# Layer 1 of a two-layer graph attention kernel: a ring of three PSUM banks, two bursts of value products, two key buffers

## The chip, the cores and the metric

The kernel runs on one core of a Trainium2 chip. The metric is the device time in microseconds (us) of one execution; lower is better. Five engines work from queues of their own and wait for each other through semaphores: TensorE (PE in the rows, PEld for its weight loads), VectorE (DVE), ScalarE (ACT), GpSimd (POOL) and SyncE (SP), which here issues the DMAs. TensorE writes to PSUM, eight banks of 512 fp32 columns on 128 partitions; VectorE and ScalarE read it.

## The reference

Two layers over 8 graphs of 2048 nodes with 128 features. Layer 0 is a graph attention with four edge kinds and a residual layer norm. The change touches layer 1 alone:

```python
def _L1_gnn_ref(x, adj, in_proj_w, in_proj_b, out_w, out_b):
    mask = jnp.where(adj[0] == 0, jnp.float32(NEG), jnp.float32(0.0))
    qkv = x @ in_proj_w.T + in_proj_b
    q, k, v = jnp.split(qkv, 3, axis=-1)          # 4 heads of 32
...
    scores = jnp.einsum('bhnd,bhmd->bhnm', q, k) / jnp.sqrt(jnp.float32(D))
    scores = scores + mask[None, None]
    attn = jax.nn.softmax(scores, axis=-1)
    out = jnp.einsum('bhnm,bhmd->bhnd', attn, v)
    out = out.transpose(0, 2, 1, 3).reshape(B, N, E)
    return out @ out_w.T + out_b
...
x = _layernorm(x + _L1_gnn_ref(...), axis=-1)
```

## The kernel before

Layer 0 leaves in DRAM what layer 1 needs: queries and keys as stacks of three 32-row parts, values and x, and a mask as bf16 values to add. Layer 1 works through 128 tiles of 128 nodes (16 to a graph). In the code `i` is the tile, `p` is i modulo 2, `b` the graph, `h` one of 4 heads and `g` one of 4 groups of 512 neighbours (4 blocks of 128).

For each tile and head TensorE makes scores against all 2048 neighbours in two halves of two matmuls (`score`), into four PSUM banks. VectorE adds the mask, takes the maximum of each half (`masked`) and negates it (`negate`). ScalarE takes the exponential of the whole row in place and sums it (`probabilities`). TensorE transposes the result in 16 blocks of 128 x 128, four to a group (`turn`), into one of two PSUM banks; ScalarE copies groups 0, 2 and 3 of each head out to `pt`, VectorE group 1 (`copy_blocks`, by the table `COPIES`). When all four heads of a tile are turned, its value products follow: for each of 16 blocks and each head one matmul with 32 columns of weights, so that the four heads stand side by side in the 128 output partitions of one bank (`values`); an fp32 product takes two passes, so a group of 16 products is x32 in the rows. The output is not yet divided by the row sums: VectorE inverts these (`invert`), widens them to 32 columns a head, TensorE turns them (`turn_wide`), ScalarE copies them out (`copy_inv`) and VectorE multiplies (`divide`). TensorE then projects with the output weights (`project`), and VectorE adds the residual and normalises (`add_residual` to `finish_norm`), with a power on GpSimd. The turned reciprocals and the projection share an eighth bank, `misc`.

Each engine's order is written out by hand. TensorE runs through a tile head by head: groups 0 and 1 of the head turned, half the scores of the head two ahead, group 2, the other half, group 3, and then one group of the value products of the tile before. So there are four bursts of products in a tile. The projection stands behind the second burst, and belongs to the tile two back. A turn waits for the copy that last used its bank, two turns back.

SyncE's queue holds the DMAs of a tile in a fixed order: the store of a finished tile, x for the residual, the queries of the next tile head by head (three loads each; a head's buffer is free when the head has been scored), a mask. There is one buffer for keys: the keys of the next graph (12 loads of 256 KB) stand between the query loads of a graph's last tile, each head behind the query load that waits for that head's last scores.

## Time and profile before

| what | value |
|---|---|
| median of 3 runs | 3288.72 us (3288.29 to 3289.68) |
| profiled execution, its own time | 3288.41 us |
| its span, first to last instruction | 3286.5 us |
| granted TensorE clock, mean over the span | 0.992 |
| PE busy / PEld busy | 3197.4 us (97%) / 2733.8 us (83%) |
| DVE busy | 2728.0 us (83%) |
| ACT busy | 2709.9 us (82%) |
| POOL busy | 671.8 us (20%) |
| largest PE groups of layer 1 | turns L1785 1171.8 us, scores L1769 732.7 us, products L1801 552.8 us |
| chain that ended last | PE 57%, of it L1785 27%, L1801 14%, L1769 14%; DMA of keys 3% |

The busy times are shares of the whole span and so mean two layers; layer 1 begins at about 1,224 us. Matmuls are pipelined: a row's time reaches from its start to the end of its last result, so rows that follow each other overlap, and what a step costs TensorE is read from start to start. In brackets stands how long the engine was idle before a row and what ended that; the name is the last of several possible releasers, and "issue" means that the profile shows none.

### The profile page before, as it was taken

How to read it: one execution, taken by the hardware profiler on the slowest of the kernel's cores; microseconds unless marked ns; L12 is line 12 of the kernel's file. 1: busy time of each engine (PE TensorE's matmuls, PEld its weight loads, DVE VectorE, ACT ScalarE, POOL GpSimd, SP SyncE). 2: the span in 40 equal slices, each digit the busy share in tenths (PEclk: the TensorE clock that was granted, in tenths of full speed). 3: DMA queues.
4: the chain of work that ended last, by engine and by line, in shares of the span. 5: the costliest groups of instructions: out<-in, count | busy, mean ns of one | idle time of the engine just before them, and what ended most of it. 6: DMA issues, size and time to landing. Idle time of an engine off the chain costs nothing.

```text
span 3286.5 us, 110093 instructions
## 1 busy us (share of the span) xinstructions
PE 3197.4 (97%) x35734; PEld 2733.8 (83%) x35734; DVE 2728.0 (83%) x6167; ACT 2709.9 (82%) x3857; POOL 671.8 (20%) x1551
## 2 busy tenths in 40 slices
PE   6999999999999969999999999999999999999999
PEld 5899999999999957888887887887887887887887
DVE  6877777777777748888888888888888888888887
ACT  6677777777777749998998998998998998998997
POOL 3544444444444430000000000000000000000000
PEclk9999999999999989999999999999999999999999
DMA  7989888888888852123114114114114114114111
GB/s 243 304 250 275 235 260 250 263 254 247 269 232 271 239 133 79 54 64 95 56 52 103 54 53 103 57 54 103 52 54 103 53 59 104 52 52 103 54 53 37
DMA packets 505236, 446.23 MB, mean 136 GB/s; under 512 B 52784, under 2 KB 461872, under 8 KB 488752
## 3 DMA queue, kind: packets, MB, share of 16 engines
q1 hardware_dynamic: 505136, 445.20, 46.6%
q14 instruction: 75, 0.61, 0.1%
q8 instruction: 25, 0.41, 0.0%
HBM read 325.19 MB, written 119.80 MB: 135 GB/s over the span
## 4 chain that ended last, share of the span: by engine, by line
PE 57%; DMA 3%; SPq 2%; issue 1%; DVE 1%; ACT 0%; POOLq 0%; POOL 0%; DVEq 0%
PE l_blocks_ L1785 27%; PE l_av_ L1801 14%; PE l_scores_ L1769 14%; DMA l_keys_<-kept_stacks 3%; PE l_misc_ L1816 2%; SPq L1654 1%; SPq L1661 1%; PE l_misc_ L1810 0%; DVE l_t_ L1909 0%; SPq L1667 0%; SPq L1685 0%; ACT l_t_ L1861 0%; SPq L1677 0%; DMA l_q_<-kept_stacks 0%; SPq L1689 0%
## 5 line engine op out<-in xcount | busy, mean ns | idle before, releaser
L1909 DVE CUSTOM_DVE_ANT_0 l_t_<-l_scores_,l_mask_ 128x1024 f32<-128x1024 f32 x1024 | 1222.0, 1214 | 54.0 <-PE l_scores_ L1769 19.4
L1785 PE MATMUL l_blocks_<-c_ident,l_t_ 128*128 128x128 f32 x8192 | 1171.8, 275 | 3.0 <-ACT l_pt_ L1866 2.9
L1785 PEld LDWEIGHTS l_blocks_<-c_ident,l_t_ 128*128 128x128 f32 x8192 | 917.5, 140 | 263.7 <-ACT l_pt_ L1866 175.6
L1861 ACT ACTIVATE l_t_<-l_t_,l_neg_max_ 128x2048 f32<-128x2048 f32 x512 | 1024.3, 2001 | 23.9 <-DVE l_neg_max_ L1915 23.9
L1866 ACT ACTIVATE l_pt_<-l_blocks_ 128x512 f32<-128x512 f32 x1536 | 855.1, 591 | 199.4 <-PE l_blocks_ L1785 198.9
L1769 PE MATMUL l_scores_<-l_keys_,l_q_ 96*128 96x512 f32 x2048 | 732.7, 439 | 35.9 <-DMA l_keys_<-kept_stacks 34.3
L1801 PE MATMUL l_av_<-l_pt_,l_v_ 128*32 128x128 f32 x16384 | 552.8, 276 | 0.0
L520 PE MATMUL l_av_<-l_xv_,l_pt_ 128*128 128x128 f32 x4096 | 521.7, 276 | 0.0
L1920 DVE COPY l_pt_<-l_blocks_ 128x512 f32<-128x512 f32 x512 | 354.1, 692 | 185.4 <-PE l_blocks_ L1785 185.4
L520 PEld LDWEIGHTS l_av_<-l_xv_,l_pt_ 128*128 128x128 f32 x4096 | 489.4, 192 | 0.1
L1801 PEld LDWEIGHTS l_av_<-l_pt_,l_v_ 128*32 128x32 f32 x16384 | 416.2, 109 | 85.8 <-issue 85.6
L621 ACT ACTIVATE l_pt_<-l_blocks_ 128x512 f32<-128x512 f32 x512 | 291.9, 596 | 190.7 <-PE l_blocks_ L508 190.7
L721 DVE CUSTOM_DVE_ANT_0 l_u_<-l_scores_,l_mask_ 128x1024 f32<-128x1024 f32 x256 | 313.4, 1225 | 122.4 <-PE l_scores_ L494 120.6
L494 PE MATMUL l_scores_<-l_xt_,l_q_ 128*128 128x512 f32 x1488 | 407.0, 409 | 0.0
L1769 PEld LDWEIGHTS l_scores_<-l_keys_,l_q_ 96*128 96x128 f32 x2048 | 310.4, 192 | 42.3 <-issue 39.6
L1743 POOL TENSOR_TENSOR l_res_<-l_x_,c_b_out 128x128 f32<-128x128 f32 x128 | 58.6, 458 | 1373.5 <-DVE l_z_ L1942 1333.7
L741 DVE SCALAR_TENSOR_TENSOR l_t_<-l_u_ 128x2048 f32<-128x2048 f32 x128 | 294.7, 2303 | 22.5 <-PE l_blocks_ L508 9.5
L494 PEld LDWEIGHTS l_scores_<-l_xt_,l_q_ 128*128 128x128 f32 x1488 | 262.5, 190 | 43.8
L508 PE MATMUL l_blocks_<-c_ident,l_t_ 128*128 128x128 f32 x2048 | 287.5, 273 | 11.0 <-ACT l_pt_ L621 10.7
L508 PEld LDWEIGHTS l_blocks_<-c_ident,l_t_ 128*128 128x128 f32 x2048 | 244.5, 141 | 45.4 <-ACT l_pt_ L621 11.9
L616 ACT ACTIVATE l_mask_<-l_adj_,c_masked 128x2048 bf16<-128x2048 int32 x128 | 256.2, 2001 | 11.7 <-DMA l_adj_<-adj 11.7
L628 ACT ACTIVATE l_t_<-l_t_,l_neg_max_ 128x2048 f32<-128x2048 f32 x128 | 256.8, 2007 | 0.3 <-DVE l_t_ L741 0.3
(91 smaller groups left out, 2246.6 us busy)
## 6 DMA issues: line engine op xcount, KB each, us to landing
l_adj_<-adj SPq DMA_DIRECT2D x128, 1024.0 KB, 6.0
l_mask_<-kept_mask SPq DMA_DIRECT2D x128, 512.0 KB, 3.3
kept_stacks<-l_qk_ SPq DMA_DIRECT2D x384, 128.0 KB, 3.6
kept_xt<-l_prep_ SPq DMA_DIRECT2D x127, 256.0 KB, 6.1
l_q_<-kept_stacks SPq DMA_DIRECT2D x1536, 16.0 KB, 1.7
l_keys_<-kept_stacks SPq DMA_DIRECT2D x96, 256.0 KB, 5.4
kept_x1v<-l_x1v_ SPq DMA_DIRECT2D x128, 128.0 KB, 4.1
l_q_<-kept_xt SPq DMA_DIRECT2D x124, 128.0 KB, 2.2
```

What stands on the lines that cost most here:

```text
L494: last = nc.tensor.matmul(scores[:, at:at + BANK], lot_q[0][:, q_part, i * P:(i + 1) * P] if held else q[p][:, q_part, :], xt[buf][:, x_pa ...
L508: last = nc.tensor.transpose(blocks[:, (g % 2) * BANK + k * P:(g % 2) * BANK + (k + 1) * P], t[p][:, m * P:(m + 1) * P], c["ident"][:])
L520: last = nc.tensor.matmul(av[:, 0:D], pt[:, m, :], xv[buf][:, m, :], start=(m == 0), stop=(m == NT - 1))
L721: nc.vector.tensor_tensor_reduce(out=u[:, cols], in0=scores[:, cols], in1=mask[p][:, cols], scale=1.0, scalar=-3.0e38, op0=ALU.add, op1=AL ...
L741: nc.vector.scalar_tensor_tensor(out=t[p][:], in0=u[:], scalar=LEAKY, in1=u[:], op0=ALU.mult, op1=ALU.max).then_inc(leaky_done, 1)
L1769: last = nc.tensor.matmul(scores[:, at:at + BANK], q[:, h, :], keys[:, h, at:at + BANK], start=True, stop=True)
L1785: last = nc.tensor.transpose(blocks[:, (g % 2) * BANK + k * P:(g % 2) * BANK + (k + 1) * P], t[:, h, m * P:(m + 1) * P], c["ident"][:])
L1801: last = nc.tensor.matmul(av[lanes, 0:P], v[:, m, lanes], pt[p][:, h, m, :], start=(m == 0), stop=(m == NT - 1))
L1861: nc.scalar.activation(t[:, h, :], t[:, h, :], ACT.Exp, bias=neg_max[:, h:h + 1], accum_out=row_sum[p][:, h:h + 1]).then_inc(prob_done, 1)
L1866: nc.scalar.activation(pt[p][:, h, g * BLOCKS:(g + 1) * BLOCKS, :].rearrange("p m n -> p (m n)"), blocks[:, (g % 2) * BANK:(g % 2 + 1) * B ...
L1909: nc.vector.tensor_tensor_reduce(out=t[:, h, cols], in0=scores[:, cols], in1=mask[p][:, cols], scale=1.0, scalar=-3.0e38, op0=ALU.add, op1 ...
L1920: nc.vector.tensor_copy(pt[p][:, h, g * BLOCKS:(g + 1) * BLOCKS, :].rearrange("p m n -> p (m n)"), blocks[:, (g % 2) * BANK:(g % 2 + 1) * ...
```

## The change

There are now two key buffers, used by graphs in turn, and the keys of the next graph are loaded one head a tile in the tiles 8 to 11 of each graph (`step`, `graph` of SyncE). The banks `blocks` and `misc` become one `ring` of three. Each turn of a group, the turned reciprocals and the projection take the next of 18 slots a tile, and a slot uses bank number slot modulo 3; each waits for the reader of the slot three back. The orders of TensorE, ScalarE and VectorE within a tile are written out anew. The value products stand in two bursts of two groups. VectorE now copies (head 1, group 0), (2, 2), (3, 0) and (3, 1), ScalarE the other twelve. The reciprocals are widened at the end of a tile and no longer with the inversion; the last step of the normalisation moves to the next tile, and the store with it (`LAG` 4). In the last tile the projection of the tile before stands ahead of the products.

Three places show what moves. First TensorE in the second tile, before: the rows are the turns (L1785, 4 to a group), scores (L1769), reciprocals (L1810) and products (L1801).

```order
L1785 MATMUL l_blocks_<-c_ident,l_t_ 128x128 x4
L1769 MATMUL l_scores_<-l_keys_,l_q_ 128x512 x2
L1785 MATMUL l_blocks_<-c_ident,l_t_ 128x128 x4
L1810 MATMUL l_misc_<-c_ident,l_inv_wide_ 128x128
L1801 MATMUL l_av_<-l_pt_,l_v_ 32x128 x16
L1785 MATMUL l_blocks_<-c_ident,l_t_ 128x128 x8
L1769 MATMUL l_scores_<-l_keys_,l_q_ 128x512 x2
L1785 MATMUL l_blocks_<-c_ident,l_t_ 128x128 x4
L1769 MATMUL l_scores_<-l_keys_,l_q_ 128x512 x2
L1785 MATMUL l_blocks_<-c_ident,l_t_ 128x128 x4
L1801 MATMUL l_av_<-l_pt_,l_v_ 32x128 x16
L1785 MATMUL l_blocks_<-c_ident,l_t_ 128x128 x8
```

And the same tile in the changed kernel (turns L1822, scores L1801, reciprocals L1847, products L1839). Behind the reciprocals stand 32 products where there were 16, and eight groups of turns stand between two bursts instead of four (six of them are shown).

```order
L1822 MATMUL l_ring_<-c_ident,l_t_ 128x128 x4
L1801 MATMUL l_scores_<-l_keys_,l_q_ 128x512 x2
L1847 MATMUL l_ring_<-c_ident,l_inv_wide_ 128x128
L1839 MATMUL l_av_<-l_pt_,l_v_ 32x128 x32
L1822 MATMUL l_ring_<-c_ident,l_t_ 128x128 x4
L1801 MATMUL l_scores_<-l_keys_,l_q_ 128x512 x2
L1822 MATMUL l_ring_<-c_ident,l_t_ 128x128 x8
L1801 MATMUL l_scores_<-l_keys_,l_q_ 128x512 x2
L1822 MATMUL l_ring_<-c_ident,l_t_ 128x128 x4
L1801 MATMUL l_scores_<-l_keys_,l_q_ 128x512 x2
L1822 MATMUL l_ring_<-c_ident,l_t_ 128x128 x8
L1801 MATMUL l_scores_<-l_keys_,l_q_ 128x512 x2
```

Second ScalarE from the end of the first tile into the second, before: exponentials (L1861), copies of turned groups (L1866) and of the reciprocals (L1873).

```order
L1861 ACTIVATE l_t_,l_row_sum_<-l_t_,l_neg_max_ 128x2048
L1866 ACTIVATE l_pt_<-l_blocks_ 128x512 x3
L1861 ACTIVATE l_t_,l_row_sum_<-l_t_,l_neg_max_ 128x2048
L1866 ACTIVATE l_pt_<-l_blocks_ 128x512 x2
L1873 ACTIVATE l_inv_t_<-l_misc_ 128x128
L1866 ACTIVATE l_pt_<-l_blocks_ 128x512
L1861 ACTIVATE l_t_,l_row_sum_<-l_t_,l_neg_max_ 128x2048
L1866 ACTIVATE l_pt_<-l_blocks_ 128x512 x3
```

And in the changed kernel (L1925, L1930, L1937): five copies run on from one tile to the next, and the reciprocals' copy and only one other stand between two exponentials.

```order
L1925 ACTIVATE l_t_,l_row_sum_<-l_t_,l_neg_max_ 128x2048
L1930 ACTIVATE l_pt_<-l_ring_ 128x512 x5
L1925 ACTIVATE l_t_,l_row_sum_<-l_t_,l_neg_max_ 128x2048
L1937 ACTIVATE l_inv_t_<-l_ring_ 128x128
L1930 ACTIVATE l_pt_<-l_ring_ 128x512
L1925 ACTIVATE l_t_,l_row_sum_<-l_t_,l_neg_max_ 128x2048
L1930 ACTIVATE l_pt_<-l_ring_ 128x512 x4
L1925 ACTIVATE l_t_,l_row_sum_<-l_t_,l_neg_max_ 128x2048
```

Third VectorE where the scores of head 1 of the next tile are masked, before: a copy of a turned group, two masked adds (each a pair of rows, the second reads out the maximum), the negation.

```order
L1920 COPY l_pt_<-l_blocks_ 128x512
L1909 ISA l_t_,l_part_max_<-l_scores_,l_mask_ 128x1024
L1909 ISA l_part_max_ 128x1
L1909 ISA l_t_,l_part_max_<-l_scores_,l_mask_ 128x1024
L1909 ISA l_part_max_ 128x1
L1915 TENSOR_SCALAR l_neg_max_<-l_part_max_ 128x1
```

In the changed kernel a second copy and the inversion stand ahead of the adds, and the widening copy stands between the second add and the negation.

```order
L1991 COPY l_pt_<-l_ring_ 128x512
L2004 RECIPROCAL l_inv_sum_<-l_row_sum_ 128x4
L1991 COPY l_pt_<-l_ring_ 128x512
L1980 ISA l_t_,l_part_max_<-l_scores_,l_mask_ 128x1024
L1980 ISA l_part_max_ 128x1
L1980 ISA l_t_,l_part_max_<-l_scores_,l_mask_ 128x1024
L1980 ISA l_part_max_ 128x1
L2010 COPY l_inv_wide_<-l_inv_sum_ 128x128
L1986 TENSOR_SCALAR l_neg_max_<-l_part_max_ 128x1
```

The diff, cut to its core (the old orders stand in the functions above):

```diff
+        RING = 3
+        BY_DVE = ((1, 0), (2, 2), (3, 0), (3, 1))
+        WIDE, PROJECTED, SLOTS = GROUPS, 2 * GROUPS + 1, HEADS * GROUPS + 2
...
-        keys = sb("keys", [STACK, HEADS, N], F32R)
+        keys = pair(sb, "keys", [STACK, HEADS, N], F32R)
...
-        blocks = ps("blocks", 2 * BANK)
+        ring = ps("ring", RING * BANK)
         av = ps("av", BANK)
-        misc = ps("misc", BANK)
...
-        COPIES = ("ADAA",) * HEADS
-        LAG = 3
+        LAG = 4
+
+        def slot(h, g):
+            return h * GROUPS + g + (h > 0) + (h > 1)
+
+        def bank(at, cols=BANK):
+            return ring[:, at % RING * BANK:at % RING * BANK + cols]
...
-                        if load_after:
-                            load_keys(b + 1, h)
+                    if head is not None:
+                        load_keys(b + 1, 1 - buf, head)
...
-                        for nt in range(2, NT - 2):
+                        for nt in range(2, NT // 2):
                             step(b, nt, nt % 2)
...
                             for p in range(2):
                                 step(b, g * 2 + p, p)
...
+                    for nt in range(NT // 2, NT):
+                        head = nt - NT // 2
+                        step(b, nt, nt % 2, None if last or head >= HEADS else head, buf)
...
-                        pe.wait_ge(prob_done, i * HEADS + (h + 1))
...
+                    pe.wait_ge(prob_done, i * HEADS + (h + 1))
+                    before = slot(h, g) - RING
+                    if before == WIDE:
+                        if not (static(i) and i == 0):
+                            pe.wait_ge(inv_t_done, i)
+                    elif before == PROJECTED:
+                        if not (static(i) and i < 2):
+                            pe.wait_ge(z_done, i - 1)
+                    elif before >= 0:
+                        k = before - (before > WIDE) - (before > PROJECTED)
+                        pe.wait_ge(*copied(i, k // GROUPS, k % GROUPS))
                     elif not (static(i) and i == 0):
-                        pe.wait_ge(*copied(i - 1, HEADS - 1, g + 2))
+                        pe.wait_ge(*copied(i - 1, HEADS - 1, GROUPS + before))
...
+                def values(i, p, groups):
...
+                    for g in groups:
+                        pe.wait_ge(v_loaded[g], (i // NT) * 16 + 16)
...
+                        last.then_inc(av_done, 1)
...
+                    turn(i, 0, 0)
+                    turn(i, 0, 1)
+                    turn(i, 0, 2)
+                    score(b, buf, nt, 2, 0)
+                    turn(i, 0, 3)
+                    score(b, buf, nt, 2, 1)
+                    if not (static(i) and i == 0):
+                        turn_wide(i - 1, copied(i, 0, WIDE - RING))
+                        values(i - 1, 1 - p, (0, 1))
+                    turn(i, 1, 0)
+                    score(b, buf, nt, 3, 0)
+                    turn(i, 1, 1)
+                    turn(i, 1, 2)
+                    score(b, buf, nt, 3, 1)
+                    turn(i, 1, 3)
...
+                        project(i - 2, copied(i, 1, 1))
+                    if more:
+                        score(*following, 0, 0)
+                    turn(i, 2, 0)
+                    turn(i, 2, 1)
+                    if more:
+                        score(*following, 0, 1)
+                    turn(i, 2, 2)
+                    turn(i, 2, 3)
+                    if not (static(i) and i == 0):
+                        values(i - 1, 1 - p, (2, 3))
+                    turn(i, 3, 0)
+                    if more:
+                        score(*following, 1, 0)
+                    turn(i, 3, 1)
+                    turn(i, 3, 2)
+                    turn(i, 3, 3)
+                    if more:
+                        score(*following, 1, 1)
...
+                project(TILES - 2, copied(TILES - 1, 3, 1))
+                turn_wide(TILES - 1, copied(TILES - 1, 3, 2))
+                values(TILES - 1, 1, range(GROUPS))
+                project(TILES - 1, copied(TILES - 1, 3, 3), at=2)
...
+                    copy_blocks(i, p, 0, 0)
+                    copy_blocks(i, p, 0, 1)
+                    copy_blocks(i, p, 0, 2)
+                    probabilities(i, p, 1)
+                    if not (static(i) and i == 0):
+                        copy_inv(i - 1)
+                    copy_blocks(i, p, 0, 3)
+                    probabilities(i, p, 2)
+                    copy_blocks(i, p, 1, 1)
+                    copy_blocks(i, p, 1, 2)
+                    copy_blocks(i, p, 1, 3)
+                    copy_blocks(i, p, 2, 0)
+                    probabilities(i, p, 3)
+                    copy_blocks(i, p, 2, 1)
+                    copy_blocks(i, p, 2, 3)
+                    if not (static(i) and i == TILES - 1):
+                        probabilities(i + 1, 1 - p, 0)
+                    copy_blocks(i, p, 3, 2)
+                    copy_blocks(i, p, 3, 3)
...
+                    more = not (static(i) and i == TILES - 1)
+                    masked(i, p, 2, 0, g + 1)
+                    masked(i, p, 2, 1, g + 1)
+                    if not (static(i) and i < 3):
+                        finish_norm(i - 3, 1 - p, g + (p - 1))
+                    negate(i, 2)
+                    copy_blocks(i, p, 1, 0)
+                    masked(i, p, 3, 0, g + 1)
+                    masked(i, p, 3, 1, g + 1)
+                    if not (static(i) and i < 2):
+                        add_residual(i - 2, p)
+                    negate(i, 3)
+                    if more:
+                        masked(i + 1, 1 - p, 0, 0, g + 1 + p)
+                        masked(i + 1, 1 - p, 0, 1, g + 1 + p)
+                    copy_blocks(i, p, 2, 2)
+                    if not (static(i) and i < 2):
+                        moments(i - 2)
+                    if more:
+                        negate(i + 1, 0)
+                    if not (static(i) and i == 0):
+                        divide(i - 1)
+                    if not (static(i) and i < 2):
+                        gather_moments(i - 2)
+                    copy_blocks(i, p, 3, 0)
+                    invert(i, p)
+                    if not (static(i) and i < 2):
+                        add_eps(i - 2)
+                    copy_blocks(i, p, 3, 1)
+                    if more:
+                        masked(i + 1, 1 - p, 1, 0, g + 1 + p)
+                        masked(i + 1, 1 - p, 1, 1, g + 1 + p)
+                    widen(i)
+                    if more:
+                        negate(i + 1, 1)
```

## Rows read from the trace of the kernel before

**Rows 1.** Windows, steady layer 1: busy us of PE, PEld, DVE, ACT, POOL; clock, DMA.
```profile
1262.00:1450.00 188.00, 188.00 (x2515) 153.36 (x2518) 167.30 (x379) 171.41 (x250) 11.54 (x23) 1.00 0.18 54
```

**Rows 2.** Timeline of TensorE in one tile: start us, us, engine, line, operation, xcount.
```profile
1798.68 0.49 PE L1816 MATMUL l_misc_<-c_w_out,l_o_t_ 128*128 128x128 f32 x2
1799.00 1.04 PE L1785 MATMUL l_blocks_<-c_ident,l_t_ 128*128 128x128 f32 x8
1799.80 0.72 PE L1769 MATMUL l_scores_<-l_keys_,l_q_ 96*128 96x512 f32 x2
1800.35 0.60 PE L1785 MATMUL l_blocks_<-c_ident,l_t_ 128*128 128x128 f32 x4
...
1801.26 0.60 PE L1785 MATMUL l_blocks_<-c_ident,l_t_ 128*128 128x128 f32 x4
1801.79 1.08 PE L1801 MATMUL l_av_<-l_pt_,l_v_ 128*32 128x128 f32 x32
1802.81 1.10 PE L1785 MATMUL l_blocks_<-c_ident,l_t_ 128*128 128x128 f32 x8
1803.66 0.71 PE L1769 MATMUL l_scores_<-l_keys_,l_q_ 96*128 96x512 f32 x2
```

**Rows 3.** Timeline of TensorE: first of the projections and the 126th.
```profile
1272.35 0.49 PE L1816 MATMUL l_misc_<-c_w_out,l_o_t_ 128*128 128x128 f32 x2
...
3266.63 0.49 PE L1816 MATMUL l_misc_<-c_w_out,l_o_t_ 128*128 128x128 f32 x2
```

**Rows 4.** Timeline, weight loads after a burst; brackets: idle time before, and its end.
```profile
1810.62 0.85 PEld L1785 LDWEIGHTS l_blocks_<-c_ident,l_t_ 128*128 128x128 f32 x8 [0.20 <-ACT l_pt_ L1866]
...
1814.48 0.30 PEld L1816 LDWEIGHTS l_misc_<-c_w_out,l_o_t_ 128*128 128x128 f32 x2 [0.20 <-issue]
```

**Rows 5.** Timeline of TensorE at the end: products and projection of the last tile.
```profile
3275.33 3.70 PE L1801 MATMUL l_av_<-l_pt_,l_v_ 128*32 128x128 f32 x128
...
3281.89 0.46 PE L1816 MATMUL l_misc_<-c_w_out,l_o_t_ 128*128 128x128 f32 x2 [2.44 <-issue]
```

**Rows 6.** Waits of TensorE for keys: the waits view, then two rows of the timeline.
```profile
PE l_scores_ L1769 <- DMA l_keys_<-kept_stacks: 13.7, 13, 1.8
...
1739.13 1.39 SPq L1661 DMA_DIRECT2D l_keys_<-kept_stacks  x3
...
1748.05 0.72 PE L1769 MATMUL l_scores_<-l_keys_,l_q_ 96*128 96x512 f32 x2 [1.69 <-DMA l_keys_<-kept_stacks]
```

**Rows 7.** Timeline of VectorE, ScalarE and TensorE, the links of the longest loop.
```profile
1811.76 0.69 DVE L1920 COPY l_pt_<-l_blocks_ 128x512 f32<-128x512 f32 x1
...
1811.84 2.01 ACT L1861 ACTIVATE l_t_<-l_t_,l_neg_max_ 128x2048 f32<-128x2048 f32 x1
...
1812.37 1.22 DVE L1909 CUSTOM_DVE_ANT_0 l_t_<-l_scores_,l_mask_ 128x1024 f32<-128x1024 f32 x1
...
1813.51 1.22 DVE L1909 CUSTOM_DVE_ANT_0 l_t_<-l_scores_,l_mask_ 128x1024 f32<-128x1024 f32 x1
...
1813.84 1.06 ACT L1866 ACTIVATE l_pt_<-l_blocks_ 128x512 f32<-128x512 f32 x2
...
1814.77 0.21 DVE L1915 TENSOR_SCALAR l_neg_max_<-l_part_max_ 128x1 f32<-128x1 f32 x1
...
1814.80 1.04 PE L1785 MATMUL l_blocks_<-c_ident,l_t_ 128*128 128x128 f32 x8
...
1815.44 0.60 ACT L1866 ACTIVATE l_pt_<-l_blocks_ 128x512 f32<-128x512 f32 x1 [0.53 <-PE l_blocks_ L1785]
...
1815.93 2.00 ACT L1861 ACTIVATE l_t_<-l_t_,l_neg_max_ 128x2048 f32<-128x2048 f32 x1
...
1816.09 0.43 PEld L1785 LDWEIGHTS l_blocks_<-c_ident,l_t_ 128*128 128x128 f32 x4 [0.22 <-ACT l_pt_ L1866]
```

**Rows 8.** Lines view, steady layer 1: the two small copies (busy us, mean ns).
```profile
L1873 ACT ACTIVATE l_inv_t_<-l_misc_ 128x128 f32<-128x128 f32 x122 | 34.8, 285 | 0.0
...
L1937 DVE COPY l_inv_wide_<-l_inv_sum_ 128x128 f32<-128x128 f32 x122 | 27.7, 227 | 4.2
```

256 lines of the change are left out of this document (108 added, 148 removed).

## The prediction

> **What bounds the kernel now.** The change touches layer 1 alone, the last 2,060 us of the span, so I read that stage by itself. First the window view [rows 1]: in a steady stretch of 188 us TensorE has a matmul in flight for all 188.00 us, ScalarE is busy for 171.41 (91%), VectorE for 167.30 (89%). One tile takes 15.80 us: the projections at 1798.68 and 1814.48 [rows 2, 4] are that far apart, and are so tile after tile. Per tile that is 14.41 us of ScalarE and 14.06 of VectorE.
>
> A matmul in flight need not mean a full array, so next the timeline of TensorE [rows 2], read from start to start. From 1799.00 to 1800.35 are 8 transposes and a pair of score matmuls, 1.35; from 1800.35 to 1801.26 are 4 transposes and a pair, 0.91. So a transpose costs 0.11 and a score pair 0.91 - 0.44 = 0.47. Value products: 128 take 3.70 [rows 5], 32 take 1.08 [rows 2], so one costs 2.62 / 96 = 0.0273 and a burst of 32 costs 0.87. From the 4 transposes at 1801.26 to the next ones at 1802.81 are 1.55; less 0.44 and 0.87 that leaves 0.24, and the 8 transposes after the burst need 0.85 to the next score where those after a projection need 0.80. A burst thus has **seams of 0.29 us**. A projection costs 0.32 less the 0.05 just named, 0.27. The sum for a tile: 64 x 0.11 = 7.04; 8 x 0.47 = 3.76; 128 x 0.0273 = 3.49; widened reciprocals 0.11; projection 0.27; 4 x 0.29 = 1.16; together 15.83 against 15.80 measured. Nothing is left over: TensorE's own order fills the tile, and the seams are part of it.
>
> The profile names ScalarE's copy as what ended the 0.20 us ahead of the transposes after a burst [rows 4]. If that were right, a third bank would remove all four such gaps. But the projection after a burst, which waits for no copy, starts after the same 0.20, put down to "issue" [rows 4]. I therefore take the gap as the cost of going from the four 32-column products to a full-width matmul. The Trainium skill's page "TensorEngine Tiling (Array Packing)", section "Key Properties", says that changing the tiling mode drains TensorE; it gives no figure, and the 0.20 after a burst fits it. By that reading two seams go; by the profile's label all four gaps of 0.20 would.
>
> The second loss is at the graph boundaries. Between the first projection and the 126th [rows 3] lie 125 tiles in 1994.28 us; 125 x 15.80 = 1975.0. The other **19.3 us** are seven boundaries, 2.8 each, where the scores wait for keys [rows 6]: the keys can be fetched only after the last score that reads the old ones.
>
> **The change, part by part.**
>
> *Two bursts in place of four.* Same 128 products; two seams fewer: 2 x 0.29 = 0.58 a tile, so TensorE's order needs 15.80 - 0.58 = 15.22. From below: the projection no longer follows a burst, which may give back up to 0.08 more, 15.14. From above: the one place where a seam could survive is inside the merged burst, where a second group's wait on the values stands; the 128 products of the last tile run through four such waits at the rate used above [rows 5], so I take no loss.
>
> *Ring of three banks, new orders on ScalarE and VectorE.* No work is added: 12 copies, 4 exponentials, 1 small copy on ScalarE, 4 copies on VectorE, as before. The waits are new: each group of turns waits for the copy three slots back, and projection and reciprocals take slots of the ring. I laid one tile out with the start-to-start times of the rows. One loop comes out longest: from the third-last turn of a tile (head 3, group 1) to its copy on VectorE 0.64 (as 1814.80 to 1815.44); copy to the next masked add 0.61; masked add to masked add 1.14; the second add and the widening copy 1.14 + 0.23; negation 0.21; exponential of head 1 2.00; reciprocal copy 0.285; copy to exponential 0.49; exponential of head 2 2.00; then the copy of head 1 group 1, which frees the projection's bank, 0.65 to the weight load [rows 7, 8]. From the projection back to that turn TensorE does 0.22 + 0.47 + 0.88 + 0.47 + 0.88 + (64 x 0.0273 + 0.29) + 0.44 + 0.47 = 5.87. The loop: 9.40 + 5.87 = **15.27**. It stands 0.05 above TensorE's 15.22: the third bank and the bursts cost the other two engines about nothing. Elsewhere in that layout the copies stand at least 0.1 us ahead of the turn that needs them. The two long bursts (2.04 with seams) come while ScalarE has an exponential to do: counted from the tile's first turn, exponentials at about 2.2 to 4.2 and 9.6 to 11.6, bursts at 2.9 to 4.7 and 10.4 to 12.3. I take **15.30**, between the loop and a few hundredths for its joins; bounds 15.14 and 15.55 (two more joins of 0.14, the widening waiting or the negation late).
>
> *The further waits on TensorE's queue* (every turn now waits for its probabilities and its bank) are register work; at 0.44 us per group of four transposes there is time for it. If that cover were gone it would show as idle time ahead of single turns, and is in the upper bound.
>
> *Two key buffers.* Twelve key loads per graph go from the last tile to tiles 8 to 11, three a tile: 1.39 us of SyncE's queue for three [rows 6], in front of the next tile's store, x1 and query loads. That is 0.46 a load; a tile's queue holds 12 query loads and three others, some 7 us of 15, with keys 8.3. The queries queued behind them are used half a tile later, so nothing waits: -19.3 us. If the cover fails the boundary keeps up to its 2.8.
>
> *The end.* Before, the last projection waits 2.44 us for the previous tile's normalisation [rows 5]; now that projection goes ahead of the 3.70 us burst, which covers the chain: -2.4. LAG 4 stores one tile later, one small DMA more at the end, inside the uncertainty.
>
> Sum, against the profiled execution's own 3288.4 (span 3286.5 and 1.9 around it; the median of the runs is 3288.7): 125 x (15.80 - 15.30) = 62.5; 19.3; 2.4. 3288.4 - 84.2 = **3204**.
>
> **The rivals.**
>
> *The loop through VectorE and ScalarE is longer than laid.* Each 0.1 us on it costs 12.5. At 15.55 to 15.80 the time is 3235 to 3267. For it: the loop already stands at the bound. Against: its links are all taken from rows. 9 in 100.
>
> *Slower: the long bursts starve ScalarE.* A burst with seams is 2.04 and the group after it 0.64 until its copy; three full banks are 3 x 0.49 = 1.47 of copying. If no exponential falls there ScalarE idles 1.2 per burst, 14.41 + 2.4 = 16.8 a tile, 125 x 1.0 - 21.7: 3392. It decides where the tile passes 15.80 + 21.7 / 125 = 15.97, that is where ScalarE idles 1.56 a tile. Against: the exponentials fall under the bursts in the layout, by 0.7 us or more. 7 in 100.
>
> *Nothing from the bursts.* If the 0.29 belongs to each group of products and not to each burst, the tile stays at 15.80 and only boundaries and end are won: 3267. Against: the last tile's 128 products. 4 in 100.
>
> *Keys still late*, since three large loads stand ahead of queries: 19.3 come back, 3223. 7 in 100.
>
> *ScalarE is the bound, TensorE is not.* The time of weight loads is 153.36 of 188 us, 82% [rows 1], less than ScalarE's 91%. If TensorE has that much room, the ring frees ScalarE, and the tile goes to its 14.41: 125 x 1.39 = 174 and 21.7, 3093. Against: the sum of TensorE's rows leaves no room. The Trainium skill's page "Perfetto Trace Analysis", section "Identifying the Most-Contended Engine", would choose this: it takes the engine with the highest occupancy and judges TensorE by the busy share of weight loads. The trace does not agree here, since transposes and 32-column products alternate loads and streams. 3 in 100.
>
> **How the numbers follow.** The forecast (tile of 15.14 to 15.55, keys hidden, 3184 to 3235) has 70 in 100; the rest as given. The range 3184 to 3238 holds the forecast, late keys and the near edge of the longer loop: 8 in 10. 0.2% is 6.6 us, about what a measurement of this kernel can tell from no change. Faster: everything but the starved ScalarE and a sliver of the longer loop, 0.91; same 0.02; slower 0.07.
>
> **What would show it.** Right: projections 15.2 to 15.4 us apart, also across boundaries; no key waits; 0.2 us gaps at two bursts a tile; TensorE near 100% in the window view, ScalarE near 94%. Wrong: a wait ahead of the projection or the turns after it, put down to ScalarE, of more than 0.2 us (the loop); ScalarE idle over 0.5 us at the bursts (starved); gaps inside the merged bursts; weights of scores waiting for keys or queries at a boundary.

## The result, and the profile after

The changed kernel takes 3260.93 us (median of 4 runs, 3259.8 to 3261.99) against 3288.57 for the kernel before on the same chip: ratio 0.9908, 95% interval 0.9896 to 0.992. The forecast was 3204 us, with 3184 to 3238 as its range, so it has the sign right and 57 us too much gain. The profiled execution takes 3261.83 us, its span is 3260.0, the mean granted clock 0.990.

The window view of the same stretch as in [rows 1] shows that TensorE is no longer full:

```profile
1262.00:1450.00 188.00, 186.26 (x2561) 161.59 (x2554) 167.44 (x385) 173.85 (x255) 11.50 (x23) 1.00 0.27 72
```

The projections, from the timeline of TensorE, answer to [rows 3] and [rows 4]:

```profile
1272.80 0.39 PE L1853 MATMUL l_ring_<-c_w_out,l_o_t_ 128*128 128x128 f32 x2
...
1805.78 0.49 PE L1853 MATMUL l_ring_<-c_w_out,l_o_t_ 128*128 128x128 f32 x2 [0.39 <-ACT l_pt_ L1930]
...
1821.30 0.49 PE L1853 MATMUL l_ring_<-c_w_out,l_o_t_ 128*128 128x128 f32 x2
...
1837.25 0.49 PE L1853 MATMUL l_ring_<-c_w_out,l_o_t_ 128*128 128x128 f32 x2 [0.39 <-ACT l_pt_ L1930]
...
3243.89 0.46 PE L1853 MATMUL l_ring_<-c_w_out,l_o_t_ 128*128 128x128 f32 x2
```

The tiles come in pairs: 1821.30 - 1805.78 = 15.52 us (below, the even tile), then 1837.25 - 1821.30 = 15.95 (usually 15.91; the odd tile). The mean of 15.52 and 15.91, 15.715, is only 0.085 less than the 15.80 before, where 0.50 were forecast. The 125 tiles between the first projection and the 126th take 3243.89 - 1272.80 = 1971.09 us, against 1994.28 in [rows 3]. From there to the end of the span are 16.1 us, before 19.9: the projection of the last tile but one now stands ahead of the last products, and 3.8 us are won where 2.4 were forecast.

The waits view from 1262 to 3240 us, in the columns of [rows 6] (us in all, times, the longest), has no wait for keys any more. It has these in their place:

```profile
PEld l_ring_ L1853 <- ACT l_pt_ L1930: 48.9, 118, 0.7
DVE l_t_ L1980 <- PE l_ring_ L1822: 34.7, 75, 0.6
ACT l_t_ L1925 <- DVE l_neg_max_ L1986: 33.7, 61, 0.8
...
PE l_ring_ L1822 <- issue: 6.5, 2, 3.4
```

The first row is where the prediction's loop closes: the projection's weight load waits for ScalarE's copy in 118 of the tiles. The next two occur about once in two tiles. The last is new: two stalls of TensorE of over 3 us.

**The loop in the even tile.** The timeline of the three engines, from the third-last turn of a tile (the first of the three in the first row) to the projection's weight load:

```profile
1811.88 1.47 PE L1822 MATMUL l_ring_<-c_ident,l_t_ 128*128 128x128 f32 x12
1812.52 0.69 DVE L1991 COPY l_pt_<-l_ring_ 128x512 f32<-128x512 f32 x1
1813.12 1.22 DVE L1980 CUSTOM_DVE_ANT_0 l_t_<-l_scores_,l_mask_ 128x1024 f32<-128x1024 f32 x1
1814.26 1.22 DVE L1980 CUSTOM_DVE_ANT_0 l_t_<-l_scores_,l_mask_ 128x1024 f32<-128x1024 f32 x1
1815.41 0.22 DVE L2010 COPY l_inv_wide_<-l_inv_sum_ 128x128 f32<-128x128 f32 x1
1815.54 0.21 DVE L1986 TENSOR_SCALAR l_neg_max_<-l_part_max_ 128x1 f32<-128x1 f32 x1
1815.79 2.01 ACT L1925 ACTIVATE l_t_<-l_t_,l_neg_max_ 128x2048 f32<-128x2048 f32 x1
1815.87 1.22 DVE L1980 CUSTOM_DVE_ANT_0 l_t_<-l_scores_,l_mask_ 128x1024 f32<-128x1024 f32 x1
1817.02 1.22 DVE L1980 CUSTOM_DVE_ANT_0 l_t_<-l_scores_,l_mask_ 128x1024 f32<-128x1024 f32 x1
1817.94 0.58 ACT L1930 ACTIVATE l_pt_<-l_ring_ 128x512 f32<-128x512 f32 x1
1818.16 0.34 DVE L2035 TENSOR_SCALAR l_normed_<-l_z_,l_mean_var_,l_rstd_ 128x128 f32<-128x128 f32 x1
1818.42 0.21 DVE L1986 TENSOR_SCALAR l_neg_max_<-l_part_max_ 128x1 f32<-128x1 f32 x1
1818.66 2.01 ACT L1925 ACTIVATE l_t_<-l_t_,l_neg_max_ 128x2048 f32<-128x2048 f32 x1
1820.66 1.55 ACT L1930 ACTIVATE l_pt_<-l_ring_ 128x512 f32<-128x512 f32 x3
1821.30 0.30 PEld L1853 LDWEIGHTS l_ring_<-c_w_out,l_o_t_ 128*128 128x128 f32 x2 [0.21 <-ACT l_pt_ L1930]
```

From the turn at 1811.88 to the projection at 1821.30 are 9.42 us; 9.40 were laid. But TensorE's way from the projection at 1805.78 back to that turn takes 1811.88 - 1805.78 = 6.10, where 5.87 were laid. The projection that has waited takes 0.37 to the next score (1806.15 by the same view) and not 0.22; the other 0.08 are in the joins. So the even tile is 15.52. Within the 9.42 the path is another than laid from the negation at 1815.54 to the exponential at 1818.66. That exponential does not wait for ScalarE's copy at 1817.94, behind which it would follow at 0.49, but for the negation at 1818.42: it starts 0.24 after it, as the exponential at 1815.79 starts 0.25 after its own negation. So the path runs over VectorE, through two more masked additions (1815.87, 1817.02) and the last step of the normalisation (1818.16), and takes 3.12 us where 2.985 were laid over ScalarE. The second masked addition with the widening takes 1.28 (1815.54 - 1814.26) where 1.37 were laid, and that nearly makes up for it.

**The odd tile** is the same but for one place on VectorE:

```profile
1799.61 0.21 DVE L1986 TENSOR_SCALAR l_neg_max_<-l_part_max_ 128x1 f32<-128x1 f32 x1
1800.35 1.23 DVE L1980 CUSTOM_DVE_ANT_0 l_t_<-l_scores_,l_mask_ 128x1024 f32<-128x1024 f32 x1 [0.53 <-PE l_ring_ L1822]
...
1803.15 2.01 ACT L1925 ACTIVATE l_t_<-l_t_,l_neg_max_ 128x2048 f32<-128x2048 f32 x1 [0.55 <-DVE l_neg_max_ L1986]
```

From the negation to the masked addition behind it are 0.74 us, in the even tile 1815.87 - 1815.54 = 0.33. The label names a turn of TensorE, but VectorE's hardware loop runs over two tiles, and its end falls just here. ScalarE then idles 0.55 for the negated maximum.

**The two long tiles** (20.54 and 21.33 us). In the timeline of TensorE the first of them reads:

```profile
1985.71 0.71 PE L1801 MATMUL l_scores_<-l_keys_,l_q_ 96*128 96x512 f32 x2
1989.81 2.10 PE L1822 MATMUL l_ring_<-c_ident,l_t_ 128*128 128x128 f32 x12 [3.39 <-issue]
1991.56 1.20 PE L1801 MATMUL l_scores_<-l_keys_,l_q_ 96*128 96x512 f32 x2
```

It stands at the end of a pair of graphs, where TensorE's outer loop, which the change brought in, jumps back. Behind it 12 transposes take 1.75 us to the next score, elsewhere 1.23. The windows view, in the columns of [rows 1], says why the pace is slower there:

```profile
1991.50:1994.30 2.80, 2.80 (x11) 2.17 (x10) 1.23 (x2) 2.54 (x3) 0.00 (x0) 0.55 0.08 18
```

The granted TensorE clock is 0.55 of full speed, for most of this stretch the lower of its two levels (1.2 GHz), where it was 1.00 before TensorE stood idle for 3.39 us. So a long idle time cost more here than the time that it lasted. The DMA view of 1985.7 to 1989.8 us, the stall itself, has one transfer (packets, MB, share) on a queue for instructions:

```profile
q8 instruction: 1, 0.02, 2.2%
```

From 1770 to 1950 us, while TensorE goes round its inner loop, this queue moves nothing. The graph boundaries without a jump show no stall.

### The profile page after: what moved, and what is told of

Same layout as the page of the kernel before. It is cut to its first block, busy times and chain, and to the rows that moved or that the text cites. A ratio compares the mean times of both kernels' runs of the same rounds, so it can differ in the third digit from the quotient of the medians.

```text
span 3260.0 us, 110725 instructions
## 1 busy us (share of the span) xinstructions
PE 3163.2 (97%) x35734; PEld 2803.3 (86%) x35734; DVE 2706.7 (83%) x6167; ACT 2709.1 (83%) x3857; POOL 671.1 (21%) x1551
## 4 chain that ended last, share of the span: by engine, by line
PE 52%; issue 6%; DVE 3%; ACT 1%; SPq 1%; DVEq 0%; ACTq 0%; DMA 0%; POOLq 0%; POOL 0%
PE l_ring_ L1822 25%; PE l_scores_ L1801 13%; PE l_av_ L1839 11%; DVE l_t_ L1980 2%; PE l_ring_ L1853 2%; ACT l_pt_ L1930 1%; ACT l_t_ L1925 0%; DVE l_neg_max_ L1986 0%; SPq L1681 0%; PE l_ring_ L1847 0%; SPq L1674 0%; DVE l_normed_ L2035 0%; DVE l_part_max_ L1980 0%; ACTq L1929 0%; SPq L1701 0%
## 5 line engine op out<-in xcount | busy, mean ns | idle before, releaser
L1822 PE MATMUL l_ring_<-c_ident,l_t_ 128*128 128x128 f32 x8192 | 1103.5, 275 | 8.1 <-issue 6.5
L1822 PEld LDWEIGHTS l_ring_<-c_ident,l_t_ 128*128 128x128 f32 x8192 | 949.9, 141 | 182.3 <-issue 35.5
L1925 ACT ACTIVATE l_t_<-l_t_,l_neg_max_ 128x2048 f32<-128x2048 f32 x512 | 1026.8, 2006 | 65.4 <-DVE l_neg_max_ L1986 57.0
L1930 ACT ACTIVATE l_pt_<-l_ring_ 128x512 f32<-128x512 f32 x1536 | 828.7, 592 | 135.8 <-PE l_ring_ L1822 128.1
L1801 PE MATMUL l_scores_<-l_keys_,l_q_ 96*128 96x512 f32 x2048 | 731.5, 439 | 23.4 <-DMA l_keys_<-kept_stacks 20.1
L1839 PE MATMUL l_av_<-l_pt_,l_v_ 128*32 128x128 f32 x16384 | 500.2, 274 | 0.2 <-ACT l_pt_ L1930 0.2
L1839 PEld LDWEIGHTS l_av_<-l_pt_,l_v_ 128*32 128x32 f32 x16384 | 431.8, 110 | 58.8 <-issue 58.8
L621 ACT ACTIVATE l_pt_<-l_blocks_ 128x512 f32<-128x512 f32 x512 | 291.9, 596 | 189.4 <-PE l_blocks_ L508 189.4
L1991 DVE COPY l_pt_<-l_ring_ 128x512 f32<-128x512 f32 x512 | 353.4, 690 | 74.5 <-PE l_ring_ L1822 58.6
L1801 PEld LDWEIGHTS l_scores_<-l_keys_,l_q_ 96*128 96x128 f32 x2048 | 311.0, 192 | 31.3 <-issue 22.1
L508 PE MATMUL l_blocks_<-c_ident,l_t_ 128*128 128x128 f32 x2048 | 288.7, 274 | 11.5 <-ACT l_pt_ L621 11.2
L508 PEld LDWEIGHTS l_blocks_<-c_ident,l_t_ 128*128 128x128 f32 x2048 | 245.4, 142 | 45.9 <-ACT l_pt_ L621 12.4
```

The costliest lines, as they stand in the source:

```text
L508: last = nc.tensor.transpose(blocks[:, (g % 2) * BANK + k * P:(g % 2) * BANK + (k + 1) * P], t[p][:, m * P:(m + 1) * P], c["ident"][:])
L1801: last = nc.tensor.matmul(scores[:, at:at + BANK], q[:, h, :], keys[buf][:, h, at:at + BANK], start=True, stop=True)
L1822: last = nc.tensor.transpose(bank(slot(h, g))[:, k * P:(k + 1) * P], t[:, h, m * P:(m + 1) * P], c["ident"][:])
L1839: last = nc.tensor.matmul(av[lanes, 0:P], v[:, m, lanes], pt[p][:, h, m, :], start=(m == 0), stop=(m == NT - 1))
L1925: nc.scalar.activation(t[:, h, :], t[:, h, :], ACT.Exp, bias=neg_max[:, h:h + 1], accum_out=row_sum[p][:, h:h + 1]).then_inc(prob_done, 1)
L1930: nc.scalar.activation(pt[p][:, h, g * BLOCKS:(g + 1) * BLOCKS, :].rearrange("p m n -> p (m n)"), bank(slot(h, g)), ACT.Copy).then_inc(pt_ ...
```

## The experiments

The theory: the loop over VectorE and ScalarE binds, it closes at the projection, VectorE's loop end lies on it in every second tile, and TensorE's outer loop costs the long tiles. Its rivals: TensorE is full in any case; the labels are right; VectorE and ScalarE are simply too busy. All ratios are to the kernel before on the same chip; 0.001 is 3.3 us.

**1. VectorE's loop turned** (`e1_rotate`): `step` is cut ahead of `divide` into `first` and `second`.

```diff
...
+                first(4, 0, 2)
                 with dve.Fori(2, TILES // 2 - 1) as g:
-                    for p in range(2):
-                        step(g * 2 + p, p, g)
+                    second(g * 2, 0, g)
+                    first(g * 2 + 1, 1, g)
+                    second(g * 2 + 1, 1, g)
+                    first(g * 2 + 2, 0, g + 1)
...
```

> VectorE's loop is turned: its end now falls ahead of the division (where VectorE waits about half a microsecond for the value products anyway) instead of ahead of the first masked addition of head 2. Theory: the loop from ScalarE's copies over VectorE back to TensorE binds, and the end of VectorE's hardware loop lies on it once in two tiles, 0.39 us. Then the odd tile (15.91 us from projection to projection) becomes as short as the even one (15.52), 0.2 us a tile over 125 tiles, about -24 us: 3237 us (3230 to 3245), and the two long tiles of 20.5 and 21.3 us stay. Rival, TensorE itself is full and the trace's own label (VectorE waits for a turn) is right: the alternation stays, 3261 us.

Measured: 3234.87 us, ratio 0.9833 (0.982 to 0.9847), 0.0075 or 25 us less than the changed kernel. The weight loads of two projections:

```profile
1784.50 0.30 PEld L1853 LDWEIGHTS l_ring_<-c_w_out,l_o_t_ 128*128 128x128 f32 x2 [0.21 <-ACT l_pt_ L1930]
1800.00 0.30 PEld L1853 LDWEIGHTS l_ring_<-c_w_out,l_o_t_ 128*128 128x128 f32 x2 [0.21 <-ACT l_pt_ L1930]
```

Both kinds of tile are now 15.50, and the two long ones stay. The label of 0.53 in the odd tile was not a wait for TensorE; the loop's end was.

**2. Two small operations behind the negations** (`e2_neg`).

```diff
-                    if not (static(i) and i < 3):
-                        finish_norm(i - 3, 1 - p, g + (p - 1))
                     negate(i, 2)
+                    if not (static(i) and i < 3):
+                        finish_norm(i - 3, 1 - p, g + (p - 1))
...
-                    widen(i)
                     if more:
                         negate(i + 1, 1)
+                    widen(i)
```

> Two small operations of VectorE (the last step of the norm, the widening of the reciprocals) are put behind the negated maxima that they stood ahead of; nothing else. Theory: both lie on the binding loop, the widening with about 0.13 us ahead of ScalarE's exponential of head 1, the norm's last step with about 0.2 to 0.26 us ahead of that of head 2. Then a tile loses 0.25 to 0.35 us until TensorE's own 15.22 binds: -30 to -43 us, 3218 to 3231 us. Rival, TensorE is full or VectorE and ScalarE are simply too busy: an order within VectorE changes nothing, 3261 us.

Measured: 3257.68 us, ratio 0.9904 (0.9889 to 0.9919): no difference from the changed kernel's 0.9908. The timeline of VectorE in an even tile says why:

```profile
1811.17 1.22 DVE L1980 CUSTOM_DVE_ANT_0 l_t_<-l_scores_,l_mask_ 128x1024 f32<-128x1024 f32 x1
1812.43 0.21 DVE L1986 TENSOR_SCALAR l_neg_max_<-l_part_max_ 128x1 f32<-128x1 f32 x1
...
1812.86 1.23 DVE L1980 CUSTOM_DVE_ANT_0 l_t_<-l_scores_,l_mask_ 128x1024 f32<-128x1024 f32 x1
1814.01 1.22 DVE L1980 CUSTOM_DVE_ANT_0 l_t_<-l_scores_,l_mask_ 128x1024 f32<-128x1024 f32 x1
1815.28 0.21 DVE L1986 TENSOR_SCALAR l_neg_max_<-l_part_max_ 128x1 f32<-128x1 f32 x1
```

The first negation follows the masked addition after 1.26 us; with the widening between them it did after 1.28 (1815.54 - 1814.26). It waits some 0.1 us for that addition's maximum anyway, and the widening had stood in this gap. Now the widening comes on top: the next masked addition follows the negation after 0.43 us instead of 0.33. The norm's last step did cost something: without it the second negation follows its addition after 1.27 instead of 1.40 (1818.42 - 1817.02). The two nearly cancel. The expected third of a microsecond was worked out from busy times, without the wait.

**3. TensorE's outer loop written out** (`e3_unroll`).

```diff
-                with pe.Fori(0, B // 2 - 1) as two:
-                    graph(two * 2 + 1, 1)
-                    graph(two * 2 + 2, 0)
+                for b in range(1, B - 1):
+                    graph(b, b % 2)
```

> TensorE's outer loop over pairs of graphs is written out, so that it has no jump back; the inner loops stay. Theory: the two tiles of 20.5 and 21.3 us (against 15.7) are TensorE's two jumps back over a body of two graphs, with 3.4 to 3.8 us of idle time labelled issue: both long tiles vanish, about -10 us, 3251 us (3249 to 3253). Rival, the keys or values of the new graph come late there, or the new code must be fetched in any case: the long tiles stay, 3261 us, or there are more of them (a written-out body is fetched at six places).

Measured: 3250.72 us, ratio 0.9876 (0.9861 to 0.9891), 0.0032 or 10.5 us less than the changed kernel. By the waits view from 1300 to 3200 us TensorE is never idle between matmuls for more than 0.5 us, and the long tiles are gone. Neither keys, values nor straight code is what stalls there, but the jump.

**4. The three together** (`e4_all`).

> The three edits together: VectorE's loop turned, the two small operations behind the negated maxima, TensorE's outer loop written out. Theory: the loop over VectorE and ScalarE falls to about 15.2 us in every tile, so that TensorE's own order (15.22 laid out from unit prices) binds: 0.45 us a tile over 125 tiles and 10 us for the long tiles, about 3195 us (3188 to 3210). Rival, TensorE is full already at 15.7: only the long tiles go, 3251 us.

Measured: 3219.0 us, ratio 0.9786 (0.9772 to 0.9799). Edits 1 and 3 alone would give 0.9801. The expected 3188 to 3210 is missed: the tile is 15.41, not 15.22, though TensorE has a matmul in flight nearly all the time (199.96 of 200 us). I took 15.40 for TensorE's own order at first, and the 0.17 us ahead of the projection for a seam like that of a burst.

**5. The projection behind the second burst** (`e8_proj`, with the edits of 4) was to test that.

```diff
-                    if not (static(i) and i < 2):
-                        project(i - 2, copied(i, 1, 1))
...
                         values(i - 1, 1 - p, (2, 3))
+                    if not (static(i) and i < 2):
+                        project(i - 2, copied(i, 2, 1))
```

> The changed kernel with all three edits, and the projection moved from between two turns of head 1 to the end of the second burst of value products (its place in the ring of banks, the residual addition and the norm's first steps move with it). Theory: the projection stood behind a burst before and shared its end; between turns it has an end of its own, the 0.17 us in which the weight load waits, so that TensorE's order is 15.40 and not the 15.22 forecast. Behind a burst it costs that no more: about 15.2 us a tile, -0.18 to -0.23 us over 125 tiles, 3191 to 3197 us, if the loop over VectorE and ScalarE lets it. Rival, the 0.17 us are a wait for ScalarE's copy, as the trace's label says, and come back at the new place: 3219 us. Second rival, the loop binds just below: 15.3 us, 3207 us.

Measured: 3202.69 us, ratio 0.9733 (0.9719 to 0.9746), tiles of 15.27; 3191 to 3197 us were expected. Most of the gain came, but its reason was not shown. The timeline of experiment 4 at the projection speaks for the wait:

```profile
1857.63 1.55 ACT L1929 ACTIVATE l_pt_<-l_ring_ 128x512 f32<-128x512 f32 x3
...
1858.26 0.30 PEld L1853 LDWEIGHTS l_ring_<-c_w_out,l_o_t_ 128*128 128x128 f32 x2 [0.17 <-ACT l_pt_ L1929]
```

From the first of the three copies to the weight load are 0.63 us, in the changed kernel 0.64 (1821.30 - 1820.66), tile after tile. A distance to another engine's instruction that stays the same, however short, speaks for a wait; the next experiment decides.

**6. Two lines of TensorE exchanged** (`e9_swap`, on the changed kernel) tells wait from seam.

```diff
-                    if not (static(i) and i < 2):
-                        project(i - 2, copied(i, 1, 1))
                     if more:
                         score(*following, 0, 0)
+                    if not (static(i) and i < 2):
+                        project(i - 2, copied(i, 1, 1))
```

> The changed kernel with two lines of TensorE's order exchanged: the projection comes behind the score pair that followed it, 0.55 us later, and nothing else changes (the end of VectorE's loop and TensorE's jumps stay). Theory: in every tile of the changed kernel the projection's weight load starts 0.05 us after ScalarE's copy that frees its bank, so the loop over VectorE and ScalarE closes there; the turns behind it need the next two copies about 0.35 us later than they stand, so the loop gets 0.34 us of slack in every tile. The even tile falls from 15.52 to TensorE's own 15.27, the odd one from 15.91 to about 15.55: 15.41 in the mean against 15.715, -38 us, 3223 us (3216 to 3230), with the two long tiles still there. Rival, the wait only moves to the next turn: 3261 us. Second rival, the loop's slack does not help because TensorE is full at 15.4: 3241 us.

Measured: 3223.19 us, ratio 0.98 (0.9786 to 0.9813). The timeline has the projections at

```profile
1798.15 0.49 PE L1853 MATMUL l_ring_<-c_w_out,l_o_t_ 128*128 128x128 f32 x2
1813.65 0.38 PE L1853 MATMUL l_ring_<-c_w_out,l_o_t_ 128*128 128x128 f32 x2
1828.91 0.49 PE L1853 MATMUL l_ring_<-c_w_out,l_o_t_ 128*128 128x128 f32 x2
```

that is, tiles of 15.50 and 15.26 where 15.55 and 15.27 were expected. With VectorE's loop end and TensorE's jumps in place, 36 us of the missing 57 come back from a score pair put ahead of the projection. Once in two tiles its weight load now starts 0.73 us behind the start of the copy that frees the bank (1813.42 and 1812.69), no longer at the fixed distance; in the other tile, behind the end of VectorE's loop, it still starts at 0.63 (1798.15 and 1797.52), so there the loop still binds.

**7. The exchange on top of the three edits** (`e10_swap_all`).

> The same exchange of two lines on top of the three edits (VectorE's loop turned, small operations behind the negated maxima, TensorE's outer loop written out). Theory: all tiles at TensorE's own 15.27, as with the projection behind a burst: 3202 us (3198 to 3206), without a wait of TensorE for ScalarE. Rival, the projection behind a burst saved the end of a burst of its own and not a wait: then the exchange leaves 15.41, 3219 us.

Measured: 3187.09 us, ratio 0.9686 (0.9673 to 0.97), the fastest here and below the expected 3198 to 3206. A window, ScalarE's copies, and two projections, the first with its weight load:

```profile
1300.00:1500.00 200.00, 200.00 (x2818) 176.08 (x2811) 185.16 (x424) 190.57 (x278) 13.10 (x26) 1.00 0.28 77
...
1849.06 1.55 ACT L1929 ACTIVATE l_pt_<-l_ring_ 128x512 f32<-128x512 f32 x3
...
1849.84 0.42 PEld L1853 LDWEIGHTS l_ring_<-c_w_out,l_o_t_ 128*128 128x128 f32 x2
...
1850.07 0.39 PE L1853 MATMUL l_ring_<-c_w_out,l_o_t_ 128*128 128x128 f32 x2
...
1865.21 0.38 PE L1853 MATMUL l_ring_<-c_w_out,l_o_t_ 128*128 128x128 f32 x2
```

The projection no longer follows the start of the copy at 0.64 but at 1.01 us. Its weight load stands at 0.78, ahead of the matmul, where in the changed kernel both begin together; so the projection takes 0.22 to the next turn (1850.29 by the same view), the price of the prediction, and not 0.37. TensorE has a matmul in flight for all 200 us, and a tile is 15.14. That is TensorE's own order, as experiment 8 confirms. The expected 15.27, taken from experiment 5, was not the floor: the order with the projection behind a burst is 0.13 us longer. By the two timelines of TensorE 0.05 of this lies at the burst's end (projection and next group 0.68 us there, turns behind a burst and projection 0.63 here) and 0.08 at the last group of head 0 and the scores behind it (0.99 against 0.91); why it lies there is not shown.

**8. One burst more** (`e12_three`, on 7) measures the seam.

```diff
                         score(*following, 0, 1)
+                    if not (static(i) and i == 0):
+                        values(i - 1, 1 - p, (2,))
                     turn(i, 2, 2)
...
-                        values(i - 1, 1 - p, (2, 3))
+                        values(i - 1, 1 - p, (3,))
```

> The kernel with the exchange and the three edits, whose tiles are at TensorE's own 15.14 us, with its second burst of value products cut in two: group 2 comes two turns earlier, group 3 stays; one burst more, nothing else. Theory: a burst's ends cost 0.29 us, the price of the prediction, or 0.31 by the rows of four bursts (0.17 ahead and 0.14 behind): 15.43 to 15.45 us a tile, +36 to +39 us, 3223 to 3226 us. Rival, the price is the 0.2 us that the weight loads stand idle at one end: 15.34 us, 3212 us. Second rival, the later turns of head 2 hold up VectorE or ScalarE and a wait comes on top, as with four bursts: 3235 us or more, with TensorE waiting for another engine in the trace.

Measured: 3225.52 us, ratio 0.9789 (0.9776 to 0.9803).

```profile
1851.19 0.38 PE L1853 MATMUL l_ring_<-c_w_out,l_o_t_ 128*128 128x128 f32 x2
1866.60 0.38 PE L1853 MATMUL l_ring_<-c_w_out,l_o_t_ 128*128 128x128 f32 x2
```

A tile is 15.41, so one burst's seams cost 15.41 - 15.14 = 0.27 us; the only idle time of TensorE ahead of turns and products is put down to "issue". The prediction's 0.29 holds to 0.02 us.

**9. Four bursts** (`e7_four`, on 4) was tried earlier for the same, and is inconclusive.

> The changed kernel with all three edits (turned loop of VectorE, small operations behind the negated maxima, TensorE's outer loop written out), and four bursts of value products again instead of two: one ahead of head 1's turns, one ahead of its last turns, one after head 2's first turns, one after head 2's last. Theory: TensorE is without a gap at 15.41 us a tile, and a burst costs 0.29 us at its ends, so two more give 15.99 us a tile: +0.58 us over 125 tiles, 3291 us. Rival, a burst's ends cost only the 0.2 us that the weight loads show idle, or less: +0.4 us or less a tile, 3269 us or below.

Measured: 3323.31 us, ratio 1.0104 (1.0088 to 1.0119), tiles of 16.22: more than two seams. A shorter first burst no longer covers ScalarE's exponential, and TensorE waits for it:

```profile
1856.10 0.65 PE L1822 MATMUL l_ring_<-c_ident,l_t_ 128*128 128x128 f32 x4 [0.36 <-ACT l_t_ L1928]
```

**10. One burst** (`e11_one`, on 5).

```diff
-                        values(i - 1, 1 - p, (0, 1))
...
-                        values(i - 1, 1 - p, (2, 3))
+                        values(i - 1, 1 - p, range(GROUPS))
```

> The kernel with the projection behind the second burst and the three edits, and one burst of all four groups instead of two, at the place of the second. Theory: TensorE's order gets shorter by one burst's ends, 0.31 us, to 14.96, but VectorE, which waits 0.64 us in each tile at the division for the burst's products, would wait 1.76 us more behind a burst twice as long; it has about 13.9 us of work in a tile of 15.27, so it binds at 13.9 + 2.4 = 16.3 us: +1.0 us over 125 tiles, about 3330 us (3280 to 3340). Rival, VectorE catches up in its other waits and TensorE binds: 14.96 us, 3164 us.

Measured: 3431.46 us, ratio 1.0429 (1.0414 to 1.0443), tiles of 16.97, some 90 us above the expected range. VectorE's wait at the division came as foreseen (2.56 in the row, 2.4 expected). With it came a wait of TensorE, not foreseen, for an exponential that the first burst had covered:

```profile
1861.94 0.29 DVE L2000 TENSOR_TENSOR l_o_t_<-l_av_,l_inv_t_ 128x128 f32<-128x128 f32 x1 [2.56 <-PE l_ring_ L1855]
...
1868.98 0.66 PE L1824 MATMUL l_ring_<-c_ident,l_t_ 128*128 128x128 f32 x4 [1.60 <-ACT l_t_ L1925]
```

**11. The kernel before with two bursts alone** (`e5_bursts`).

```diff
-                        if not (static(i) and i == 0):
-                            values(i - 1, 1 - p, h)
+                        if h % 2 and not (static(i) and i == 0):
+                            values(i - 1, 1 - p, h - 1)
+                            values(i - 1, 1 - p, h)
```

> The kernel before with one edit: the value products of groups 0 and 1 are issued together after head 1's turns and those of groups 2 and 3 after head 3's, so two bursts instead of four; the two banks for turned blocks, the order on ScalarE and VectorE and the one key buffer stay. Theory: TensorE is full before, and a burst costs 0.29 us at its ends beside its products, so two bursts fewer give 0.58 us a tile over 125 tiles, -72 us, 3217 us, as far as the rest can follow. Rival: with two banks the bursts after heads 0 and 2 cover the wait for the copies of the last turned blocks; without them TensorE waits there once in each of two heads (a copy of 0.5 to 0.7 us, of which turns cover a part), which eats the gain: 3270 us or more, with waits of TensorE for the copies of ScalarE in the trace, and possibly slower than before.

Measured: 3480.45 us, ratio 1.0576 (1.0562 to 1.0591), tiles of 17.43.

```profile
1845.38 1.15 PE L1785 MATMUL l_blocks_<-c_ident,l_t_ 128*128 128x128 f32 x8 [0.79 <-ACT l_pt_ L1867]
...
1854.24 1.15 PE L1785 MATMUL l_blocks_<-c_ident,l_t_ 128*128 128x128 f32 x8 [0.91 <-ACT l_pt_ L1867]
```

With two banks and the old orders every head without a burst behind it ends in a wait for a copy. The merged bursts pay only together with the third bank and the new orders; this run does not tell those two apart.

**12. The kernel before with two key buffers alone** (`e6_keys`): SyncE's part and TensorE's nested loops are those of the changed kernel, the order of a tile that of the kernel before.

> The kernel before with the two key buffers alone: keys of the next graph are loaded a head at a time in the second half of a graph, TensorE's loops are nested by graph as in the changed kernel (so that the buffer is a constant), and SyncE's orders are those of the changed kernel. Order of the tile, bursts and banks stay. Theory: the eight graph starts lose the wait for keys, 19.3 us, and the two jumps back of the outer loop add about 5 us each, so -9 us: 3280 us (3276 to 3284), with two tiles of about 20 to 21 us and no others over 16.2. Rival, the long tiles of the changed kernel come from its new order and not from the jump: -19 us, 3270 us, all tiles near 15.8.

Measured: 3282.52 us, ratio 0.9977 (0.9968 to 0.9986), about -8 us. All tiles but two are 15.8 to 16.0; the two take 20.6 and 20.9:

```profile
1988.18 1.08 PE L1824 MATMUL l_av_<-l_pt_,l_v_ 128*32 128x128 f32 x32
1992.55 1.96 PE L1808 MATMUL l_blocks_<-c_ident,l_t_ 128*128 128x128 f32 x8 [3.28 <-issue]
```

So the boundaries gave back what was forecast, and half of it went into the jumps that the second buffer brought with it.

## Why the prediction was wrong

*TensorE's order, 15.22: right within its bounds.* Without any wait it is 15.14 (experiment 7, two lines exchanged), the lower bound that was named for a projection that follows no burst. The price of a burst's seams, 0.29, measured 0.27 (experiment 8). The Trainium skill's page "TensorEngine Tiling (Array Packing)", section "Key Properties", says that a change of tiling mode drains TensorE; the trace agrees as far as it goes, with 0.20 us idle of the weight loads after each burst under changing labels; that a drain is their cause, no run shows by itself. The merged burst showed no seam inside: its 64 products take 1.95 us in the timeline, 32 took 1.08 in [rows 2], so the second group adds 0.87.

*The longest loop, 15.27: this step failed.* It was right that a loop over VectorE and ScalarE stands next to TensorE's order and closes at the projection; experiment 6 shows that by itself. But the loop is longer than laid, for two reasons. TensorE's way from the projection to the turn was laid at 5.87; it takes 6.10. Of the difference 0.15 are the projection, 0.37 where it has waited and its weight load can't run ahead, 0.22 where it has not (experiment 7). And the layout was made for one tile and put the end of VectorE's loop at nothing, while in every second tile that end costs 0.39 us on this very path. So a tile is 15.52 or 15.91 instead of 15.30: from the first projection to the 126th that is 1971.09 - 125 x 15.30 - 10.4 (the long tiles) = 48 us of the 57. Experiment 1 takes back 25 of it at the loop's end. That the part on VectorE and ScalarE came out at 9.42 for 9.40 was luck: a third of it runs over other instructions than laid and is 0.14 longer, and smaller errors the other way hide it.

A reader can see where the warning lay: the loop was 0.05 above TensorE's order, all its links were sums of a tenth here and there, and a loop has no slack that absorbs an error. The wait that the prediction named as the sign of a longer loop, ahead of the projection and put down to ScalarE, is the row that appeared. The rival "longer than laid" (15.55 to 15.80, 3235 to 3267) is what happened; it had 9 in 100.

*Register work of the added waits at nothing:* no run tests it by itself. What was not costed at all are the loops themselves: besides VectorE's, the nested loops of TensorE, of which two jumps cost 10.4 us (20.54 + 21.33 less two tiles of 15.715), removed by experiment 3 and reproduced without the new order in experiment 12. With the loop written out the even tile is also 15.46 instead of 15.52, perhaps through simpler waits; no run settles that.

*Keys, 19.3: right*, with no key wait left, less those jumps. *The end, 2.4:* 3.8. *Starved ScalarE:* not in this kernel, where ScalarE is busy for 173.85 of 188 us. With one burst twice as long (experiment 10) something like it comes: by the waits views ScalarE's copies wait 254.2 us for turns there, up to 3.2 at a time, and 42.7 us in experiment 5. *ScalarE as the bound:* wrong; with a tile of 15.14 ScalarE is busy for 190.57 of 200 us and TensorE still sets the pace.

The sum, from 3204: 48 for the loop, 10 for the jumps, 1 less for the ends, gives 3261, the measured time.

## What to carry to other kernels

When a change removes the bound, the next one must be known as exactly as the gain: a loop over several engines that is laid out within some per cent of the bound is the bound until slack is shown, and it is worth asking which single instruction closes it. Here two exchanged lines were worth 36 us, more than the whole change had given. Hardware loops belong into the layout: put each engine's loop end where that engine waits anyway, and count the jumps that a new nesting adds. Merging bursts saves their seams only while what stands between the turns still covers the exponentials and copies of the other engines; experiments 9 to 11 pay for it with waits of TensorE.
